# Joined key-tile products, full-height key passes, new slots and later inner weights in an attention and MLP kernel

## Chip, cores and metric

The kernel runs on one core of a Trainium2 chip. The metric is device time in microseconds, a median of several runs; the profile is of one more execution.

## What is computed

The input has 16 batches of 512 rows of 256 numbers. Each batch passes through two layers, with a residual sum around each:

```python
x = x + attention(layernorm(x))      # 8 heads, scores of 128 + 32 numbers, softmax over 512 keys
x = x + mlp(layernorm(x))            # inner width 1024
# attention
c_q, c_kv = h @ W_DQ + b_DQ, h @ W_DKV + b_DKV           # 32 numbers a row
q = [c_q @ W_UQ + b_UQ, c_q @ W_QR + b_QR]; k = [c_kv @ W_UK + b_UK, h @ W_KR + b_KR]
o = softmax(q k^T / sqrt(160)) @ (c_kv @ W_UV + b_UV);   out = o @ W_O + b_O
# mlp
q(W) = clip(round(W / (mean|W| + 1e-5)), -1, 1)
h = relu(y @ q(W1)^T + b1);  out = h @ q(W2)^T + b2
```

## The kernel before

The weights of the key and query side are multiplied into one matrix first, so that a head's keys are made from 64 numbers a row (T2) by the passes G0 and G1 (four heads each) and GB (a bias row for each head). The value side is folded likewise: products run against V, 32 numbers a row, and a matrix M takes the place of W_UV and W_O.

The work is a pipeline over batches, written out by hand for each engine. `steps` runs steps -2 to 17. Step s works on four batches at once: it prepares batch s+2 (layer norm, its transposes X0 and X1, the projection K, the passes G0 and GB), finds the row maxima of batch s+1, computes exponentials and products of batch s, and runs the MLP of batches s-1 and s-2. A step has 32 slots (n = 0 to 31), and each engine goes through the slots in order; every engine has one in-order queue, and semaphores join them.

In slot n TensorE does, in this order: a score pass for batch s (L898, bank `ST[n % 2]`, head and key tile by n), the A task that `TASKS_A` names for n, the key pass m = n + LEAD (L910, bank `MX[m % 2]`), whose row maxima VectorE takes (L694), the F task that `TASKS_F` names, and at some slots the sums and products. A key pass waits until the reduction two before it is done. m from 32 on belongs to batch s+2: that first key pass waits for `ks_in[0]`, that is for everything of that batch's key rows.

- Scores: ScalarE takes the exponential of each score bank (L542, E). GpSimd adds the key tiles 0 to 2 of E into esum (L469).
- `sums` (L866 to L875): 128x32 weights of ones against esum and the last key tile of E; four heads side by side in the columns of the array, full fp32, so each instruction of the program is two of the profile. It runs at slots 16 and 0.
- `product` (L877 to L885): V against one key tile of E, four heads side by side, into bank U. Before, one product at each of slots 5, 9, 13, ... and the last of a group at slot 1.
- `dve_norm` (LT, rec, back, un): VectorE turns the sums round, inverts them and scales U.
- A tasks: X0, X1 (transposes of xln), K (fp32 projection, two outputs through ScalarE and VectorE), G0, G1, GB (two passes each, L945 and L946), V (L949), R (maxima of a batch turned into rows of CQS, L953; it waits for all 32 maxima of the batch, and the next step's scores wait for it).
- F tasks: H0 to H7 (four passes, L980 and L981; relu on ScalarE, copy hh on VectorE L781, rest hl on GpSimd L449), O0, O1 (L968), Y0 to Y3 (16 passes of 256 columns, L989 and L990), T0, T1 (transposes of yln). They share one bank GF, so each waits until the one before it has been read.
- G0 and G1 leave their result in gst: ScalarE writes one half (L600), VectorE the other (L766). SP then issues twelve DMAs from gst into KS (`keys`, L371). GB leaves a row in grow, which SP sends to a scratch tensor in HBM (gscr, L410) and back into KS (`key_rows`, L375); behind the first of the two it issues a load of x (L421), and behind the second one of xln (L387). SP is one in-order queue: keys of G0, output tile 2, gscr, output tile 3, load of x, key rows.
- `V_AT`, `S_AT`, `G_AT` say in which slot VectorE, ScalarE and GpSimd take their part of each task, (n, 0) ahead of the slot's reduction and (n, 1) behind it.
- `other_weights` (step -1): mean of |W1| and |W2| on ScalarE (L501), clipping on VectorE (L645 to L649), turning on TensorE through four banks (L857), copies on ScalarE (L524); and M and battn. The weights lie in the buffers E, esum and x2.

Of the kernel before, what the change touches and what calls it, by code (L numbers as in the profile page):

```python
# [5 lines left out]
F32 = mybir.dt.float32  # L6
# [5 lines left out]
P = 128  # L12
# [12 lines left out]
V_AT = {"LT1": (1, 0), "rec1": (1, 1), "H4": (2, 0), "back1": (2, 0), "un1": (2, 1), "G1": (3, 0),  # L25
# [36 lines left out]
def layer_kernel(nc, x, W_DQ, b_DQ, W_UQ, b_UQ, W_DKV, b_DKV, W_UK, b_UK, W_UV, b_UV, W_QR, b_QR, W_KR, b_KR,  # L62
# [22 lines left out]
    with ctx:  # L85
# [14 lines left out]
        ones32 = sb("ones32", [P, 32])  # L100
        neghalf = sb("neghalf", [P, NT])
# [48 lines left out]
        w1n = Ef[:, 0:2048].rearrange("p (n d) -> p n d", n=NF)  # L150
        w2n = Ef[:, 2048:4096].rearrange("p (n f) -> p n f", n=KD)
        wo = Ef[:, 4096:6144].rearrange("p (h n) -> p h n", h=H)
        wuq = Ef[0:DC, 6144:7168]
        wuk = Ef[0:DC, 7168:8192]
        Sf = esum[:, :, :].rearrange("p h s -> p (h s)")
        wuv = Sf[0:DC, 0:1024]
        LQ = Sf[:, 1024:1288].rearrange("p (h c) -> p h c", h=H)
        RK = Sf[:, 1288:1544].rearrange("p (h c) -> p h c", h=H)
        uvT = Sf[:, 1544:1800].rearrange("p (h c) -> p h c", h=H)
        X0f = x2[0][:, :, :].rearrange("p t d -> p (t d)")  # L160
        AF = X0f[:, 0:GCOLS]
        buv = X0f[:, 264:520].rearrange("p (h c) -> p h c", h=H)
        bsum = X0f[:, 520:776]
        bkT = X0f[:, 776:784]
        bqk = X0f[:, 784:792]
        ones128 = X0f[:, 792:920]
        gsum = X0f[:, 920:922]
        gcol = X0f[:, 922:924]
        grec = X0f[:, 924:926]
        negmagic = X0f[:, 926:927]  # L170
        X1f = x2[1][:, :, :].rearrange("p t d -> p (t d)")
        wqr = X1f[0:DC, 0:256]
        bot = X1f[:, 256:512]
        brow = X1f[0:H, 512:896].rearrange("h (k p) -> h k p", k=3)
        b1row = X1f[0:H, 896:1024]
        wabs = hid[:, :, :].rearrange("p f s -> p (f s)")
        onehot = un[0:H, :, :].rearrange("k g s -> k (g s)").rearrange("k (h p) -> k h p", h=H)

# [7 lines left out]
        TURN = (U, GF, ST[1], ST[0])  # L186
# [5 lines left out]
        w_f1 = sem("w_f1")  # L192
        w_f2 = sem("w_f2")
# [14 lines left out]
        su_pe = sem("su_pe")  # L208
        su_dve = sem("su_dve")
        su_act = sem("su_act")  # L210
# [47 lines left out]
        N_QK, N_QR, N_K, N_F2, N_O = 4, 2, 8, 3, 4  # L258
# [72 lines left out]
        def _(sp):  # L331
# [19 lines left out]
            at = loads(w_f1)  # L351
            at(w1n, W1.rearrange("(n p) d -> p n d", p=P))
# [4 lines left out]
            at = loads(w_f2)  # L357
            at(w2n, W2.rearrange("(n p) f -> p n f", p=P))
            at(b1row, b1.rearrange("(n p) -> n p", p=P))
            at(b2row[:, :], b2.rearrange("(a n) -> a n", a=1).broadcast_to([P, D]))  # L360
# [4 lines left out]
            at(bot, b_O.rearrange("(a n) -> a n", a=1).broadcast_to([P, D]))  # L365

# [16 lines left out]
            def step(st):  # L383
# [29 lines left out]
                if st.sm:  # L413
                    if not st.full and s == 0:
                        sp.wait_ge(su_act, 12)
                        sp.wait_ge(su_dve, 7)
                        sp.wait_ge(su_pe, 12)
                        sp.wait_ge(aw_done, 1)
# [12 lines left out]
        def _(pool):  # L431
# [5 lines left out]
            g.memset(ones128, 1.0).then_inc(cst, 1)  # L437
            g.memset(neghalf[:, :], -0.5).then_inc(o_sent[1], 16)
            g.memset(ones32[:, :], 1.0).then_inc(o_sent[0], 16)
            g.memset(negmagic, -MAGIC).then_inc(cst, 1)  # L440
            for i in range(2):
                g.memset(shift[i][:, :, 0:3 * DC].bitcast(F32), 0.0)
                g.memset(shift[i][:, :, 3 * DC:KM].bitcast(F32), 1.0).then_inc(cst, 1)
            pool.wait_ge(cst, 6)
# [6 lines left out]
            def step(st):  # L451
                s = st.s
                for n in range(SLOTS):
# [566 lines left out]
```

## Time and profile before

| | |
|---|---|
| median of 3 runs | 1064.28 us (1063.12 to 1064.98) |
| the profiled execution | 1064.33 us, span 1062.1 us |
| PE busy | 943.7 us (89%) |
| DVE busy | 714.9 us (67%) |
| ACT busy | 545.7 us (51%) |
| POOL busy | 587.2 us (55%) |
| mean granted clock of TensorE | 0.979 |

The span runs from the first to the last instruction. Matmuls overlap in the array, so a busy TensorE is not one at its peak; the distance of two starts says more than a duration. Steps 2 to 13 are the same work over and over; step 7 is the one read most closely here, from 490.79 us on.

### The profile page before, as it was taken

The page shows a single profiled execution, that of the slowest core. Times are in us where ns is not written, and L with a number is a line of the kernel's source. Part 1 is how long each engine was busy: PE and PEld are TensorE (multiplying, and loading weights), DVE is VectorE, ACT ScalarE, POOL GpSimd, SP SyncE. Part 2 cuts the span into 40 slices and gives each one's busy share as a digit, 9 for nine tenths or more (in the row PEclk, how much of TensorE's full clock was granted, in tenths as well). Part 3 has the DMA queues.
Part 4 walks back from the last instruction along what each step waited for, and adds up shares of the span by engine and source line. Part 5 has one row for each costly group of instructions (what it writes and reads, how often), then busy time and mean ns, then how long its engine had stood idle before and what let it go on. Part 6 is the DMA issues. An engine that isn't in the chain of part 4 may idle for free.

```text
span 1062.1 us, 17255 instructions
## 1 busy us (share of the span) xinstructions
PE 943.7 (89%) x5034; PEld 566.4 (53%) x5034; DVE 714.9 (67%) x1361; ACT 545.7 (51%) x966; POOL 587.2 (55%) x450
## 2 busy tenths in 40 slices
PE   4487899899999989899998989999998989999897
PEld 2154344565656555465555555565655646564566
DVE  2366658767677676867677676767777676764364
ACT  2234446555555555646465555555465555646432
POOL 1003535737486674737576573747576473759550
PEclk9988989999999999999999999999999999999998
DMA  7212212112021213112131312202121311110100
GB/s 180 74 43 63 72 38 72 39 44 77 25 78 48 81 38 86 44 34 76 28 82 43 86 38 66 64 25 77 37 82 38 91 38 46 56 47 2 40 14 27
DMA packets 51927, 59.39 MB, mean 56 GB/s; under 512 B 9920, under 2 KB 37376, under 8 KB 51808
## 3 DMA queue, kind: packets, MB, share of 16 engines
q1 hardware_dynamic: 51872, 58.80, 20.4%
q14 instruction: 39, 0.32, 0.1%
q8 instruction: 16, 0.26, 0.1%
HBM read 21.28 MB, written 8.91 MB: 28 GB/s over the span
## 4 chain that ended last, share of the span: by engine, by line
PE 66%; DVE 16%; issue 6%; ACT 5%; SPq 2%; DMA 2%; POOL 1%; DVEq 0%; ACTq 0%; POOLq 0%
PE bMX L910 9%; PE bST L898 9%; PE bU L883 9%; PE bGF L989 5%; PE bGF L990 5%; PE bGF L980 4%; DVE shift L694 4%; PE bGF L981 3%; PE bL L872 3%; PE bGA L939 3%; PE bL L874 3%; PE bGF L968 3%; DVE hh L781 2%; SPq L371 2%; ACT xln L547 2%
## 5 line engine op out<-in xcount | busy, mean ns | idle before, releaser
L694 DVE TENSOR_REDUCE shift<-bMX 128x1 fp32r<-128x512 f32 x512 | 346.9, 687 | 179.1 <-PE bMX L910 176.0
L542 ACT ACTIVATE E<-bST 128x512 f32<-128x512 f32 x512 | 295.5, 595 | 282.5 <-PE bST L898 271.2
L910 PE MATMUL bMX<-KS,CQX 98*128 98x512 f32 x512 | 232.0, 457 | 35.9 <-DVE shift L694 21.2
L469 POOL TENSOR_TENSOR esum<-E 128x512 f32<-128x512 f32 x128 | 162.9, 1285 | 129.3 <-ACT E L542 127.6
L898 PE MATMUL bST<-CQS,KS 106*128 106x512 f32 x512 | 229.3, 450 | 0.0
L898 PEld LDWEIGHTS bST<-CQS,KS 106*128 106x128 f32 x512 | 97.5, 191 | 147.8 <-issue 70.5
L469 POOL TENSOR_TENSOR esum<-esum,E 128x512 f32<-128x512 f32 x128 | 163.5, 1289 | 22.5 <-ACT E L542 22.5
L449 POOL TENSOR_TENSOR hl<-hid,hh 128x512 fp32r<-128x512 f32 x116 | 152.9, 1328 | 22.3 <-DVE hh L781 22.3
L910 PEld LDWEIGHTS bMX<-KS,CQX 98*128 98x128 f32 x512 | 100.1, 197 | 85.8 <-DVE shift L694 50.6
L472 POOL TENSOR_TENSOR x<-x,b2row 128x1024 f32<-128x1024 f32 x16 | 38.3, 2395 | 191.4 <-ACT yln L555 191.4
L883 PE MATMUL bU<-E,V 128*32 128x512 f32 x1024 | 139.8, 618 | 0.0
L989 PE MATMUL bGF<-w2T,hh 128*128 128x256 f32 x464 | 116.4, 288 | 6.5 <-POOL hl L449 3.3
L612 ACT ACTIVATE hid<-bGF,b1col 128x512 f32<-128x512 f32 x119 | 81.9, 689 | 72.9 <-PE bGF L981 72.8
L990 PE MATMUL bGF<-w2T,hl 128*128 128x256 f32 x464 | 115.9, 287 | 0.0
L781 DVE CAST hh<-hid 128x512 fp32r<-128x512 f32 x128 | 99.5, 777 | 15.0 <-ACT hid L612 15.0
L980 PE MATMUL bGF<-yh,w1T 128*128 128x512 f32 x238 | 98.2, 413 | 12.0 <-DVE yl L778 10.4
L989 PEld LDWEIGHTS bGF<-w2T,hh 128*128 128x128 f32 x464 | 90.4, 195 | 9.3 <-issue 7.7
L981 PE MATMUL bGF<-yl,w1T 128*128 128x512 f32 x238 | 93.9, 395 | 0.0
L990 PEld LDWEIGHTS bGF<-w2T,hl 128*128 128x128 f32 x464 | 90.6, 195 | 2.3
L738 DVE STREAM_TRANSPOSE un<-bL 128x512 f32<-128x512 f32 x32 | 23.0, 718 | 60.6 <-PE bL L874 60.6
L980 PEld LDWEIGHTS bGF<-yh,w1T 128*128 128x128 f32 x238 | 44.9, 189 | 34.8 <-DVE yl L778 14.4
L968 PE MATMUL bGF<-M,un 128*128 128x256 f32 x248 | 59.6, 383 | 1.9 <-DVE un L748 1.6
(157 smaller groups left out, 1076.3 us busy)
## 6 DMA issues: line engine op xcount, KB each, us to landing
KS<-gst SPq DMA_DIRECT2D x384, 64.0 KB
xln<-in_L_attn_h_t SPq DMA_DIRECT2D x16, 512.0 KB, 4.2
x<-in_L_attn_h_t SPq DMA_DIRECT2D x16, 512.0 KB, 3.7
out<-ob SPq DMA_DIRECT2D x64, 128.0 KB, 1.7
CQS<-CQX SPq DMA_DIRECT2D x16, 192.0 KB, 2.5
E<-in_L_ffn_W SPq DMA_DIRECT2D x2, 1024.0 KB, 6.0
E<-in_L_attn_W_O SPq DMA_DIRECT2D x1, 1024.0 KB
gscr<-grow SPq DMA_DIRECT2D x16, 32.0 KB
```

The lines of the kernel that those rows point to most:

```text
L449: g.tensor_tensor(hl[:, f, :], hid[:, f % 4, :], hh[:, f, :], ALU.subtract).then_inc(hl_done, 1)
L469: g.tensor_tensor(esum[:, j, :], first, E[:, kt, j, :], ALU.add).then_inc(es_done, 1)
L542: a.activation(E[:, kt, j, :], ST[n % 2][:, :], ACT.Exp, scale=SCALE).then_inc(e_done, 1)
L694: v.reduce_max(shift[p][:, t, KM + head:KM + head + 1], MX[m % 2][:, :], AX.X).then_inc(mx_done, 1)
L781: v.tensor_copy(hh[:, i, :], hid[:, i % 4, :]).then_inc(hh_done, 1)
L883: last = mm(U[j * DC:(j + 1) * DC, :], V[p][:, kt, :], E[:, kt, j, :], start=(kt == 0), stop=(kt == NT - 1))
L898: mm(ST[n % 2][:, :], KS[st.par][:, gr * G + j, kt * P:(kt + 1) * P], CQS[st.par][:, :], start=True, stop=True).then_inc(st_full, 1)
L910: mm(MX[m % 2][:, :], CQX[p][:, t * P:(t + 1) * P], KS[p][0:KM, head, :], start=True, stop=True).then_inc(mx_full, 1)
L980: mm(bk[:, :], w1T[:, k, f], yh[:, k, :], start=(k == 0), stop=False)
L981: last = mm(bk[:, :], w1T[:, k, f], yl[:, k, :], start=False, stop=(k == KD - 1))
L989: mm(bk[:, 0:D], hh[:, f, q], w2T[:, f, :], start=(f == 0), stop=False)
L990: last = mm(bk[:, 0:D], hl[:, f, q], w2T[:, f, :], start=False, stop=(f == NF - 1))
```

## The change

- `LEAD` goes from 4 to 6: key passes and their reductions run six slots ahead of their step's slot. The first key pass of the next batch is then in slot 26 instead of 28.
- The A tasks, F tasks and the other engines' slots are laid out anew; G0 goes from slot 16 to 18, GB from 18 to 20, R from 30 to 28, V from 3 to 5, H2 and H3 to neighbouring slots.
- The products of key tiles 0 and 1 stand together in slots 8 and 24, those of tiles 2 and 3 directly behind the sums in slots 16 and 0.
- The second pass of G0, G1 and GB (L946) reads all 128 rows of A2 and T2; rows 0 to 63 of A2 are set to zero once.
- What was `other_weights` in step -1 is parted. M and battn stay there (`output_weights`, earlier slots). The MLP's weights are loaded behind the keys of step -1, into hid, yln and x2[1], and measured, clipped, turned (through GF alone, one group of four every second slot) and copied in step 0 (`inner_weights`).
- GpSimd adds battn in slot 1 of the next step instead of slot 29.

```diff
-TASKS_A = {1: "G1", 3: "V", 9: "X0", 11: "X1", 13: "K", 16: "G0", 18: "GB", 30: "R"}
-TASKS_F = {0: "H4", 2: "H5", 4: "H6", 6: "H7", 8: "O0", 10: "O1", 12: "Y0", 14: "Y1", 16: "Y2", 18: "Y3",
-           20: "T0", 22: "T1", 24: "H0", 26: "H1", 28: "H2", 30: "H3"}
-LEAD = 4
+TASKS_A = {1: "G1", 5: "V", 11: "X0", 13: "X1", 15: "K", 18: "G0", 20: "GB", 28: "R"}
+TASKS_F = {2: "H4", 4: "H5", 6: "H6", 8: "H7", 10: "O0", 12: "O1", 14: "Y0", 17: "Y1", 19: "Y2", 21: "Y3",
+           23: "T0", 25: "T1", 26: "H0", 28: "H1", 29: "H2", 30: "H3"}
+LEAD = 6
-V_AT = {"LT1": (1, 0), "rec1": (1, 1), "H4": (2, 0), "back1": (2, 0), "un1": (2, 1), "G1": (3, 0),
-        "ln stats a": (3, 1), "H5": (4, 0), "ln stats b": (4, 1), "H6": (6, 0), "ln nmr": (7, 0), "H7": (8, 0),
-        "O0": (9, 0), "O1": (11, 0), "ln2 stats": (12, 1), "Y0": (13, 1), "K": (14, 0), "Y1": (15, 0),
-        "ln2 nmr": (15, 1), "LT0": (17, 0), "G0": (17, 0), "rec0": (17, 1), "Y2": (17, 1), "back0": (18, 0),
-        "un0": (18, 1), "GB": (19, 0), "Y3": (19, 1), "T0": (21, 0), "T1": (23, 0), "H0": (26, 0), "H1": (28, 0),
-        "H2": (30, 0), "H3": (31, 1)}
-S_AT = {"ln a": 7, "ln b": 8, "ln2 a": 17, "ln2 b": 18}
-G_AT = {"pow": 6, "pow2": 14, "b2": 19, "battn": 29, "H4": 3, "H5": 5, "H6": 7, "H7": 9, "H0": 27, "H1": 29, "H2": 31,
+V_AT = {"LT1": (0, 1), "rec1": (0, 1), "back1": (1, 0), "un1": (1, 1), "G1": (2, 0), "H4": (3, 0),
+        "ln stats a": (4, 1), "H5": (5, 0), "ln stats b": (5, 1), "H6": (7, 0), "ln nmr": (7, 1), "H7": (9, 0),
+        "O0": (11, 0), "O1": (13, 0), "ln2 stats": (13, 1), "Y0": (15, 0), "K": (16, 0), "ln2 nmr": (16, 0),
+        "LT0": (16, 1), "rec0": (16, 1), "back0": (16, 1), "un0": (17, 0), "Y1": (18, 0), "G0": (19, 0), "Y2": (20, 0),
+        "GB": (21, 0), "Y3": (22, 0), "T0": (24, 0), "T1": (26, 0), "H0": (27, 1), "H1": (29, 0), "H2": (30, 0),
+        "H3": (31, 1)}
+S_AT = {"ln a": 8, "ln b": 9, "ln2 a": 18, "ln2 b": 19}
+G_AT = {"battn": 1, "pow": 6, "pow2": 15, "b2": 20, "H4": 4, "H5": 6, "H6": 8, "H7": 10, "H0": 28, "H1": 30, "H2": 31,
...
@@ sync engine
-            at = loads(w_f1)
-            at(w1n, W1.rearrange("(n p) d -> p n d", p=P))
...
+                if not st.full and s == -1:
+                    at = loads(w_f)
+                    at(w1n.rearrange("p (n d) -> p n d", n=NF), W1.rearrange("(n p) d -> p n d", p=P))
+                    for i in range(KD):
+                        at(w2n[i], W2[i * P:(i + 1) * P, :])
...
@@ vector engine, step 0
+            def inner_weights(n):
+                if n == 6:
+                    dve.wait_ge(gsum_full, 1)
...
+                if n == 7:
+                    v.tensor_scalar(w1n, w1n, grec[:, 0:1], -1.0, ALU.mult, ALU.max).then_inc(clip_done, 1)
+                if n == 9:
+                    dve.wait_ge(clip_done, 1)
+                    v.tensor_scalar(w1n, w1n, 1.0, MAGIC, ALU.min, ALU.add).then_inc(clip_done, 1)
+                if n == 11:
+                    for w in w2n:
+                        v.tensor_scalar(w, w, grec[:, 1:2], -1.0, ALU.mult, ALU.max).then_inc(clip_done, 1)
+                if n == 13:
+                    dve.wait_ge(clip_done, 4)
+                    for w in w2n:
+                        v.tensor_scalar(w, w, 1.0, MAGIC, ALU.min, ALU.add).then_inc(clip_done, 1)
...
@@ tensor engine, step 0
+                i = n // 2 - 7
+                if n % 2 == 0 and 0 <= i < 8:
+                    pe.wait_ge(clip_done, 2 if i < 4 else 6)
+                    wait(pe, turn_done, i)
+                    for j in range(4):
...
+                        last = tr(GF[:, j * P:(j + 1) * P], src, ident[:, :])
+                    last.then_inc(turn_full, 1)
...
@@ tensor engine, step
                     if n == 0 and st.out:
                         sums(s - 1, 1)
+                        product(s - 1, 1 - st.par, 1, 2)
+                        product(s - 1, 1 - st.par, 1, 3)
                     if n == 16 and st.sm:
                         sums(s, 0)
-                    if n == 1 and st.out:
-                        product(s - 1, 1 - st.par, 1, NT - 1)
-                    if n >= 5 and n % 4 == 1 and st.sm:
-                        product(s, st.par, (n - 5) // 16, (n - 5) // 4 % NT)
+                        product(s, st.par, 0, 2)
+                        product(s, st.par, 0, 3)
+                    if n in (8, 24) and st.sm:
+                        product(s, st.par, n // 16, 0)
+                        product(s, st.par, n // 16, 1)
...
@@ tensor engine, G tasks
                     mm(GA[:, :], A1[:, c:c + P], T2[:, :], start=True, stop=False)
-                    last = mm(GA[:, :], A2[W:2 * W, c:c + P], T2[W:2 * W, :], start=False, stop=True)
+                    last = mm(GA[:, :], A2[:, c:c + P], T2[:, :], start=False, stop=True)
```

## Rows read from the trace of the kernel before

**Rows 1.** Page, part 2: TensorE's granted clock in 40 equal slices.

```profile
PEclk9988989999999999999999999999999999999998
```

**Rows 2.** Windows: length; busy time of PE, PEld, DVE, ACT, POOL; clock, DMA share, GB/s.

```profile
485.53:524.66 39.13, 36.07 (x191) 22.04 (x190) 30.11 (x60) 21.50 (x39) 26.64 (x21) 1.00 0.11 29
524.66:545.89 21.23, 20.02 (x118) 11.81 (x116) 13.59 (x25) 11.77 (x22) 10.90 (x8) 1.00 0.39 107
490.79:508.10 17.31, 15.21 (x75) 7.79 (x74) 14.46 (x29) 8.98 (x16) 11.94 (x10) 1.00 0.20 51
...
907.89:1062.10 154.21, 137.00 (x786) 91.42 (x784) 85.20 (x158) 69.59 (x122) 86.11 (x63) 0.97 0.09 28
84.94:131.32 46.38, 36.87 (x151) 16.60 (x151) 30.17 (x53) 23.48 (x42) 21.09 (x18) 0.87 0.24 63
131.32:183.50 52.18, 48.88 (x218) 24.66 (x219) 35.91 (x72) 28.09 (x51) 25.26 (x19) 0.88 0.21 56
```

**Rows 3.** Timeline, TensorE: start, length, line, operation, tiles, rows by columns, count.

```profile
481.77 0.39 PE L898 MATMUL bST<-CQS,KS 106*128 106x512 f32 x1
482.00 0.39 PE L910 MATMUL bMX<-KS,CQX 98*128 98x512 f32 x1
482.32 1.06 PE L883 MATMUL bU<-E,V 128*32 128x512 f32 x8
...
483.66 0.40 PE L910 MATMUL bMX<-KS,CQX 98*128 98x512 f32 x1
...
492.41 1.06 PE L872 MATMUL bL<-esum,ones 128*32 128x512 f32 x8
493.29 1.04 PE L874 MATMUL bL<-E,ones 128*32 128x512 f32 x8
...
524.66 0.40 PE L945 MATMUL bGA<-T,A 128*128 128x512 f32 x1
525.00 0.50 PE L946 MATMUL bGA<-T,A 64*128 64x512 f32 x1
525.43 0.50 PE L910 MATMUL bMX<-KS,CQX 98*128 98x512 f32 x1
525.77 0.28 PE L989 MATMUL bGF<-w2T,hh 128*128 128x256 f32 x1
```

**Rows 4.** Chain of waits, step 0 and into step 2: start, length, what.

```profile
127.48 3.80 DMA KS<-gscr
...
238.37 1.85 DMA gscr<-grow
240.23 3.90 DMA KS<-gscr
...
244.25 0.50 PE bMX L910
```

**Rows 5.** Timeline, all engines, steady step: G0's end, its sends, the key rows.

```profile
530.40 0.71 DVE L766 SCALAR_TENSOR_TENSOR gst<-bGA,bG,gst 128x512 fp32r<-128x512 f32 x1
...
530.66 1.08 ACT L555 ACTIVATE yln<-x,nmr,rstd 128x256 f32<-128x256 f32 x2
...
531.14 7.49 SPq L371 DMA_DIRECT2D KS<-gst  x12
...
541.33 0.26 SPq L375 DMA_DIRECT2D KS<-gscr  x1
```

**Rows 6.** Windows of step 0: a gap of TensorE, and the time behind it.

```profile
127.80:131.30 3.50, 0.00 (x0) 0.00 (x0) 0.36 (x1) 0.60 (x1) 3.50 (x4) 0.78 0.88 267
131.30:137.00 5.70, 5.67 (x19) 2.90 (x20) 1.63 (x3) 1.80 (x4) 2.24 (x1) 0.54 0.01 4
```

**Rows 7.** Timeline: the longest gap of the steady step; by line: VectorE's H copies.

```profile
506.46 0.50 PE L910 MATMUL bMX<-KS,CQX 98*128 98x512 f32 x1 [1.05 <-DVE shift L694]
...
L781 DVE CAST hh<-hid 128x512 fp32r<-128x512 f32 x8 | 6.4, 802 | 0.0
```

**Rows 8.** Timeline, VectorE, step -1: the second half of the second clipping.

```profile
70.04 1.23 DVE L649 TENSOR_SCALAR E<-E 128x2048 f32<-128x2048 f32 x1
```

More of the change, by code:

```diff
@@ L100, in layer_kernel @@
         ones32 = sb("ones32", [P, 32])
+        ones128 = sb("ones128", [P, P])
+        wsum = sb("wsum", [P, 8])
         neghalf = sb("neghalf", [P, NT])
@@ L179, in layer_kernel @@
+        w2n = [w[:, :, :].rearrange("p t d -> p (t d)") for w in (yln, x2[1])]
+        gsum, gcol, grec, negmagic = wsum[:, 0:2], wsum[:, 2:4], wsum[:, 4:6], wsum[:, 6:7]
         tq = bank[0][:, 0:H * DC].rearrange("p (h c) -> p h c", h=H)
@@ L191, in layer_kernel @@
         w_o = sem("w_o")
[L192 to L193 removed]
+        w_f = sem("w_f")
         cst = sem("cst")
@@ L207, in layer_kernel @@
         aw_done = sem("aw_done")
-        su_pe = sem("su_pe")
-        su_dve = sem("su_dve")
-        su_act = sem("su_act")
+        uv_turned = sem("uv_turned")
+        uv_done = sem("uv_done")
+        b1_turned = sem("b1_turned")
+        b1_done = sem("b1_done")
+        m_full = sem("m_full")
+        m_done = sem("m_done")
+        ba_full = sem("ba_full")
+        ba_done = sem("ba_done")
+        abs_done = sem("abs_done")
+        gsum_full = sem("gsum_full")
+        scale_done = sem("scale_done")
+        clip_done = sem("clip_done")
+        turn_full = sem("turn_full")
+        turn_done = sem("turn_done")
         x_in = sem("x_in")
@@ L413, in step @@
                 if st.sm:
[L414 to L418, printed above, removed]
+                    if not st.full and s == 1:
+                        sp.wait_ge(turn_done, 8)
                     if st.ffn:
@@ L453, in step @@
                 for n in range(SLOTS):
+                    if st.out and n == G_AT["battn"]:
+                        pool.wait_ge(xr_in, s * 16)
+                        g.tensor_tensor(x2[1 - st.par][:, :, :], x2[1 - st.par][:, :, :],
+                                        battn[:, None, :].broadcast_to([P, NT, D]), ALU.add).then_inc(xb_done, 1)
                     if st.a and n == G_AT["pow"]:
@@ new lines, in output_weights @@
+            def output_weights(n):
+                if n == 6:
+                    act.wait_ge(uv_turned, 1)
+                    a.activation(uvT, tv, ACT.Copy)
+                    a.activation(buv, tbv[:, :, None].broadcast_to([P, H, DC]), ACT.Copy).then_inc(uv_done, 1)
+                if n == 10:
+                    act.wait_ge(m_full, 1)
+                    a.activation(M[:, :, :].rearrange("p g d -> p (g d)"), ST[0][:, :], ACT.Copy)
+                    a.activation(bsum, ST[1][:, 0:D], ACT.Copy, scale=1.0 / DC).then_inc(m_done, 1)
@@ new lines, in inner_weights @@
+            def inner_weights(n):
+                if n == 0:
+                    act.wait_ge(w_f, 16 * N_F)
+                    a.activation(hh[:, 0:4, :].rearrange("p f s -> p (f s)"), w1n, ACT.Abs,
+                                 accum_out=gsum[:, 0:1]).then_inc(abs_done, 1)
+                if n == 2:
+                    a.activation(hh[:, 4:6, :].rearrange("p f s -> p (f s)"), w2n[0], ACT.Abs,
+                                 accum_out=gsum[:, 1:2]).then_inc(abs_done, 1)
+                    a.activation(hh[:, 6:8, :].rearrange("p f s -> p (f s)"), w2n[1], ACT.Abs,
+                                 accum_out=wsum[:, 7:8]).then_inc(abs_done, 1)
+                i = n // 2 - 7
+                if n % 2 == 1 and 0 <= i < 8:
+                    act.wait_ge(turn_full, i + 1)
+                    if i < 4:
+                        dst = w1T[:, i // 2, (i % 2) * 512:(i % 2 + 1) * 512]
+                    else:
+                        dst = w2T[:, 2 * (i - 4):2 * (i - 4) + 2, :].rearrange("p n d -> p (n d)")
+                    a.activation(dst, GF[:, :], ACT.Identity, bias=negmagic).then_inc(turn_done, 1)
@@ L567, in step @@
                     if not st.full and s == -1:
-                        other_weights(n)
+                        output_weights(n)
+                    if not st.full and s == 0:
+                        inner_weights(n)
             def act_a_task(st, task, n):
@@ L699, in step @@
                     if not st.full and s == -1:
-                        other_weights(n)
+                        output_weights(n)
+                    if not st.full and s == 0:
+                        inner_weights(n)
             def dve_task(st, task):
```

184 lines of the change are left out of this document (69 added, 115 removed).

## Prediction

> **What bounds the kernel now.** The order of reading was: page, clock, stages, one steady step instruction by instruction, and last the chain of waits. The page shows TensorE's granted clock below full in the first sixth of the span and near its end, and full between [rows 1]. So the kernel is a long steady part with a ragged start. The steady part repeats every 60.36 us; I cut it where the change cuts it, at the first key pass (L910) of the next batch and at the pass G0 (L945/L946), because between them lies a round trip through the DMA queue. Stretch 1, from the first key pass to G0, takes 39.13 us, in which TensorE is busy 36.07 and VectorE 30.11; stretch 2, from G0 to the next first key pass, takes 21.23 us with TensorE busy 20.02 [rows 2]. TensorE sets the pace, busy 92% and 94%; VectorE follows with 77% in stretch 1. The timeline of TensorE shows where its time leaks [rows 3]: ordinary passes follow each other every 0.23 us, but around products (L883, 128x32 weights) and around the 64-row pass (L946) the starts are further apart. The chain of waits shows a second thing that the busy shares hide: in the first full step the key rows landed 0.12 us before the key pass that needs them [rows 4]. The round trip is nearly as long as its cover already.
>
> **Products and sums side by side.** From a key pass at 482.00 to the next at 483.66 there are 1.66 us; without the product two ordinary passes would take 0.46, so a product alone costs 1.20 us [rows 3]. Where a second 128x32 group follows directly (L874 behind L872) it costs 493.29 - 492.41 = 0.88 [rows 3]. Each joint that falls away is worth 0.31 us. A batch has ten such groups, standing singly; the new order has four blocks, so six joints go: 1.86 us a step. A product now also waits for the exponentials of slot 7 and 23, one slot old; at one pair of passes and an H task (4 x 0.23) ahead of it, about 1.4 us for a 0.6 us activation, I cost that wait at nothing, at most 0.3.
>
> **Padded key passes.** The clean place is 524.66 to 525.77: three distances where the ordinary 0.23 would give 0.70; they take 1.11, so the 64-row pass costs 0.41 over an ordinary one [rows 3]. There are three a step: 1.23 us. No row shows this pass at 128 rows, but the key and score passes of 98 and 106 rows follow each other at 0.23; bounds 0 and 0.41 saved, taken 0.41. A rule of the Trainium skill speaks against the padding: TensorEngine Tiling (Array Packing), section Theoretical Speedup, has a contraction of 64 rows or fewer gain up to 2x from row tiling. By it the narrow form would be the one to keep, and this term would be zero or a loss; the row shows the lone narrow pass paying instead.
>
> So TensorE's own work falls by about 3.1 us a step. By that alone the period would be 57.3.
>
> **New slots and LEAD 6.** Stretch 1 used to run from slot 28 to slot 16; it now runs from slot 26 (26 + 6 = 32 is the first key pass of the next batch) to slot 18. What enters: four more slots of one score and one key pass, 4 x 0.47 = 1.87; H0 and H1, eight passes, 1.86; the products and sums now in it are blocks of four, two and four groups, at 0.88 each and 0.32 for the ends of a block 3.84 + 2.08 + 3.84 = 9.76, against one pair of sums and five lone products, 2.08 + 5 x 1.20 = 8.08, so +1.68; G1 padded, -0.41. Sum +5.0: 44.1 us, with its stalls as before. VectorE gains four reductions (0.69), H0 and H1 (0.80 each by [rows 7]) and the normalisation of one group, about 6.7, and comes to 36.8 us of 44.1, 83% where it was 77%; so I expect the idle time of this stretch (39.13 - 36.07 = 3.1 now) to stay, not to shrink: V waits less (slot 5 instead of 3), H2 and H3 in neighbouring slots and the key passes of slots 4 to 8 wait more.
>
> Stretch 2 keeps slots 18 to 26: eight pairs of passes 3.7, G0 and GB 0.9, Y2 and Y3 (16 passes each of half the columns, so 0.12 apart) 3.8, one block of products 2.1, T0 and T1 0.8 (an estimate, four short transposes each): 11.3 us of cover in place of 21.2. Under it lies the round trip. G0's pass to the end of VectorE's gst: at least 2.4 (two passes and the way through the array 0.7, then the same 128x512 elements on ScalarE and on VectorE, 0.7 each by the 0.71 of gst [rows 5], and issue); ScalarE now has the first half of ln2 (1.08 [rows 5]) ahead of it in slot 18, so 3.3. End of gst (530.40 + 0.71) to the issue of the key rows (541.33): 10.2 us, twelve DMA issues in 7.5 and the trip over gscr, all in SP's queue in that order and untouched by the change [rows 5]. Landing: 3.90 us in the first full step [rows 4], 3.80 in step 0, where it ends the gap of [rows 6], and about 2 at best, as the same view has 1.85 for the transfer to gscr [rows 4]; taken 3.5, since a 512 KB load of x stands ahead in every full step. Sum 17.0, bounds 14.7 and 17.4. TensorE arrives after 11.3 and stands for about 5 us at the first key pass; the scores, H0 and the rest of slot 26 stand behind it in its queue, VectorE and ScalarE run dry. The trip is thus no longer covered, and its cover was the four slots that LEAD and the later G0 take away. The Trainium skill, DMA: Bandwidth & Descriptors, section Anatomy of one DMA, has a fixed part of about 2.0 us, nearly constant (for DMAs issued by GpSimd). By it the trip would be 15.5 and the final time some 20 us lower; the 3.90 decides for the longer one.
>
> Period without the clock: 44.1 + 17.0 = 61.1 us.
>
> **The clock.** In step 0 TensorE stood 3.50 us for the same transfer; in the 5.70 us behind it the granted clock was 0.54, the lower level (1.2 GHz) for most of them [rows 6]. In the steady step its longest gap is 1.05 us [rows 7] and the clock stays at 1.00 [rows 2]. A 5 us gap in each step will bring the fall each time; 4 to 5 us of passes at half speed cost 2 to 2.5, less what H2 and H3 would have waited: 2.1. Period 63.2, +2.8 a step, 12 steps from 183.50 to 907.89 [rows 2]: +34.
>
> **Start and end.** Steps 0 and 1 took 46.38 and 52.18 us between first key passes [rows 2]. Their cover in stretch 2 lacks the Y tasks (and in step 0 T too), about 8 us against 17; they also get the added slots, and step 0 the clipping of the inner weights on VectorE (four operations of about 1.2 [rows 8], six in the new form, some 3 us on the path), 32 transposes and 8 copies, which fall into waiting time. Estimate +6 and +4. In step -1 the work that leaves looks large, but the first key pass there waits for the same round trip: only the second clipping, two such operations, stands ahead of gst on VectorE [rows 8]. Worth 2.5 us, bounds 0 and 5; what is late next is the trip. The end gets six remaining slots instead of four and the clock's 2.1, and loses twelve joints (3.7): +0.5. The battn addition of GpSimd moves to slot 1, nine slots ahead of O0: nothing, and the length of one addition if that cover were gone.
>
> Sum: 34 + 10 - 2.5 + 0.5 = +42 us on the profiled execution of 1064.33, which is the median within 0.05: **1106 us**.
>
> **Rivals.** (B) The trip is late, but the clock holds or its fall is hidden behind VectorE: 61.1 a step, 12 x 0.7 + 8 - 3 = +14: 1078. For it: VectorE is near its limit in stretch 1. Against: in the gap of 3.50 us the clock fell before the gap ended, to a mean of 0.78 [rows 6]. (C) Faster: TensorE's savings carry through. With the trip at 14.7 and stretch 1 at 42 the period is 57, the total -12 x 3.4 + 8 = -33: 1031, and in between up to 1062; it decides where both stretches together come below 59.7. For it: 3.1 us a step are really gone, and I can be wrong on the stalls by 2 us. Against: cover of 11.3 is below even the short trip. (D) A second fall of the clock: VectorE holds back the key passes of slots 4 to 8, where three H tasks, the transposes of un and the statistics stand; three gaps of 0.6 to 2 us in 8 would bring half clock over the block of products: +2.5 in 14 steps: 1141. For it: 14.46 us of VectorE's work in 17.31 us at that part of the step already [rows 2]. (E) The change doesn't do what it says: the distances of [rows 3] belong to the waits for weights and not to the change of shape, and stay: 1106 + 35, as D.
>
> **Chances.** Forecast 0.43 (1090 to 1120), B 0.22, C 0.20, D 0.12, E 0.03. The range 1050 to 1136 leaves out the lower half of C and the outer part of D and E, under 2 in 10. A measurement of this kernel tells 0.2% from no change: slower by more 0.77 (the forecast, B, D, E, less 0.03 of B's edge), within 0.2% 0.04, faster 0.19.
>
> **What would show it.** Right: the first key pass of each batch is the longest gap of TensorE, released by the DMA of the key rows, 4 to 6 us, followed by a half-clock window; six of ten distances around 128x32 groups at 0.88; L946 at 0.23. Wrong: that gap under 3 us, the period below 60.4, or a full clock throughout.

## The result, and the profile after

| | before | after |
|---|---|---|
| median of four runs each (us) | 1063.92 (1063.12 to 1064.98) | 1130.72 (1123.21 to 1135.38) |
| ratio, 95% interval | | 1.0621 [1.0561, 1.0680] |
| profiled execution, and its span (us) | 1064.33, 1062.1 | 1123.21, 1121.1 |
| full step, first key pass to first key pass, mean of 12 (us) | 60.37 | 63.96 |

The changed kernel is 6.2% slower. The profiled execution is the fastest of its four runs, 7.5 us under their median, so what is read from the trace explains 59 us of the 67.

The page of the changed kernel: the clock, the chain and the costliest key-pass group. The key pass L910 is L932 now, the score pass L920, a product L905, the sums L894 and L896, G's two passes L972 and L973.

```profile
PEclk9566888998989899898989989898989989899999
...
PE 55%; SPq 12%; DVE 10%; DMA 8%; ACT 7%; issue 7%; POOL 1%; ACTq 0%; DVEq 0%; POOLq 0%
...
L932 PE MATMUL bMX<-KS,CQX 98*128 98x512 f32 x512 | 241.6, 477 | 121.9 <-DMA KS<-gscr 83.6
```

Where [rows 1] had full clock through the whole steady part, every second or third slice of this one has a dip: something happens once a step. The chain runs through SP's queue and DMAs for a fifth of the span, and key passes waited 83.6 us for key rows.

Windows of one full step, cut as in [rows 2] (length; busy time of PE, PEld, DVE, ACT, POOL; clock, DMA share, GB/s): stretch 1, stretch 2, the time behind the gap, and below them the tail and steps 0 and 1.

```profile
512.91:561.12 48.21, 45.17 (x230) 28.72 (x231) 33.88 (x69) 23.23 (x42) 26.07 (x20) 0.90 0.11 32
561.12:577.88 16.76, 11.63 (x78) 8.70 (x76) 9.14 (x15) 8.99 (x17) 11.04 (x8) 0.97 0.42 115
...
577.88:584.20 6.32, 6.32 (x18) 5.16 (x19) 3.41 (x4) 2.37 (x4) 2.02 (x2) 0.55 0.16 55
...
961.92:1121.06 159.14, 137.37 (x795) 95.99 (x795) 84.40 (x158) 69.15 (x123) 85.53 (x62) 0.97 0.09 27
84.35:138.92 54.57, 41.76 (x177) 23.68 (x177) 37.27 (x60) 29.34 (x52) 21.65 (x16) 0.78 0.23 61
138.92:194.36 55.44, 47.09 (x218) 25.77 (x218) 36.53 (x71) 28.27 (x53) 26.02 (x20) 0.87 0.18 45
```

Stretch 2 is shorter than before by 4.5 us, but TensorE works only 11.63 of its 16.76; stretch 1 is longer by 9.1. Behind the gap the clock is 0.55, the lower level (1.2 GHz) for nearly all of 6.3 us.

The chain of waits through stretch 2 of that step shows what its length is made of.

```profile
561.83 0.47 ACT yln L560
562.37 0.42 issue
562.80 0.68 ACT gst L607
563.50 0.76 DVE gst L783
564.28 0.53 SPq L371
...
571.19 0.59 SPq L371
572.03 0.37 SPq L380
572.61 1.83 DMA gscr<-grow
574.46 3.30 DMA KS<-gscr
577.76 0.12 issue
577.88 0.79 PE bMX L932
```

G0's two passes start at 561.12. ScalarE's yln and gst and VectorE's gst take until 564.26, twelve issues until 571.8, the trip over gscr 1.83 and the landing 3.30. Compare [rows 4]: in the kernel before, the chain of waits went over the key rows at the start, in step 0 and into step 2, and in no later step.

The timeline of TensorE, the end of stretch 2 and two blocks of products and sums.

```profile
539.62 3.39 PE L905 MATMUL bU<-E,V 128*32 128x512 f32 x16
...
554.51 0.39 PE L932 MATMUL bMX<-KS,CQX 98*128 98x512 f32 x1
554.83 1.07 PE L894 MATMUL bL<-esum,ones 128*32 128x512 f32 x8
555.72 1.04 PE L896 MATMUL bL<-E,ones 128*32 128x512 f32 x8
556.57 1.90 PE L905 MATMUL bU<-E,V 128*32 128x512 f32 x16
558.40 0.50 PE L920 MATMUL bST<-CQS,KS 106*128 106x512 f32 x1
...
561.12 0.40 PE L972 MATMUL bGA<-T,A 128*128 128x512 f32 x1
561.36 0.40 PE L973 MATMUL bGA<-T,A 128*128 128x512 f32 x1
561.59 0.39 PE L932 MATMUL bMX<-KS,CQX 98*128 98x512 f32 x1
561.82 0.39 PE L920 MATMUL bST<-CQS,KS 106*128 106x512 f32 x1
...
572.27 0.48 PE L920 MATMUL bST<-CQS,KS 106*128 106x512 f32 x1
577.88 0.79 PE L932 MATMUL bMX<-KS,CQX 98*128 98x512 f32 x1 [5.13 <-DMA KS<-gscr]
```

Three readings. From G0's first pass over the padded one and the key pass to the score pass behind them (561.82) it is 0.70, where the same three distances took 1.11 in [rows 3]. The block of four groups takes 558.40 - 554.51 = 3.89 from key pass to score pass, where 3.84 and one ordinary distance of 0.23, together 4.07, were worked out. And the block at 539.62 takes 3.39 where the same sixteen matmuls at 556.57 take 1.90: there the clock was down a second time in the step, 26 us after the gap. Of the twelve full steps six show this second fall; stretch 1 is 48.2 to 48.4 us in them and 45.7 to 47.0 (46.4 on average) in the other six.

The sum over the whole span, intervals between first key passes: up to the first one -0.6, step 0 +8.2, step 1 +3.3, twelve full steps 12 x 3.60 = +43.2, tail +4.9: +59.0, which is the difference of the spans.

### The profile page after: what moved, and what is told of

Read it like the earlier page. It is cut to its first block, busy times and chain, and to the rows that moved or that the text cites. A ratio compares the mean times of both kernels' runs of the same rounds, so it can differ in the third digit from the quotient of the medians.

```text
span 1121.1 us, 17278 instructions
## 1 busy us (share of the span) xinstructions
PE 938.4 (84%) x5036; PEld 612.5 (55%) x5036; DVE 711.4 (63%) x1363; ACT 530.7 (47%) x968; POOL 583.4 (52%) x451
## 4 chain that ended last, share of the span: by engine, by line
PE 55%; SPq 12%; DVE 10%; DMA 8%; ACT 7%; issue 7%; POOL 1%; ACTq 0%; DVEq 0%; POOLq 0%
SPq L371 11%; PE bU L905 8%; PE bMX L932 7%; PE bST L920 6%; PE bGF L1007 5%; PE bGF L995 5%; PE bGF L1008 4%; DMA KS<-gscr 4%; DVE shift L709 4%; PE bGF L1016 3%; ACT hid L619 3%; PE bL L894 3%; PE bGF L1017 3%; DMA gscr<-grow 3%; PE bGA L966 3%
## 5 line engine op out<-in xcount | busy, mean ns | idle before, releaser
L932 PE MATMUL bMX<-KS,CQX 98*128 98x512 f32 x512 | 241.6, 477 | 121.9 <-DMA KS<-gscr 83.6
L920 PE MATMUL bST<-CQS,KS 106*128 106x512 f32 x512 | 226.7, 447 | 1.9 <-ACT E L547 1.8
L932 PEld LDWEIGHTS bMX<-KS,CQX 98*128 98x128 f32 x512 | 105.9, 208 | 178.5 <-issue 68.5
L920 PEld LDWEIGHTS bST<-CQS,KS 106*128 106x128 f32 x512 | 102.5, 201 | 75.5 <-issue 57.4
L905 PE MATMUL bU<-E,V 128*32 128x512 f32 x1024 | 132.8, 639 | 0.0
L798 DVE CAST hh<-hid 128x512 fp32r<-128x512 f32 x128 | 95.7, 747 | 56.5 <-ACT hid L619 54.7
L1007 PE MATMUL bGF<-yh,w1T 128*128 128x512 f32 x238 | 107.6, 452 | 18.0 <-ACT hid L619 13.8
L1008 PE MATMUL bGF<-yl,w1T 128*128 128x512 f32 x238 | 103.4, 434 | 0.0
L1007 PEld LDWEIGHTS bGF<-yh,w1T 128*128 128x128 f32 x238 | 51.1, 215 | 42.1 <-ACT hid L619 28.3
L905 PEld LDWEIGHTS bU<-E,V 128*32 128x32 f32 x1024 | 31.8, 115 | 75.0 <-issue 68.8
L1008 PEld LDWEIGHTS bGF<-yl,w1T 128*128 128x128 f32 x238 | 50.8, 214 | 11.2
```

The lines of the kernel that those rows point to most:

```text
L905: last = mm(U[j * DC:(j + 1) * DC, :], V[p][:, kt, :], E[:, kt, j, :], start=(kt == 0), stop=(kt == NT - 1))
L920: mm(ST[n % 2][:, :], KS[st.par][:, gr * G + j, kt * P:(kt + 1) * P], CQS[st.par][:, :], start=True, stop=True).then_inc(st_full, 1)
L932: mm(MX[m % 2][:, :], CQX[p][:, t * P:(t + 1) * P], KS[p][0:KM, head, :], start=True, stop=True).then_inc(mx_full, 1)
L1007: mm(bk[:, :], w1T[:, k, f], yh[:, k, :], start=(k == 0), stop=False)
L1008: last = mm(bk[:, :], w1T[:, k, f], yl[:, k, :], start=False, stop=(k == KD - 1))
```

## Experiments

Unless said otherwise a ratio is to the kernel before on the same chip, and "a step" is the mean of the full steps in the profile, with its stretches 1 and 2. The runs with joins alone, padding alone, both, and GB first with LEAD 4 are from one chip, where the kernel before took 1063.19 us; the others are from a second one, where it took 1064.43 and 1065.22. A difference of two runs across these chips can be off by 1 or 2 us for that reason alone.

**One number undone: LEAD back to 4.** Everything else is the changed kernel.

```diff
-LEAD = 6
+LEAD = 4
```

> The changed kernel with LEAD back at 4 and nothing else: the first key pass of the next batch stands in slot 28 again. Theory (uncovered trip of the keys, then half clock): the cover from G0 to that pass grows by two pairs of passes, H0 and R, about 2.2 us, and the gap of TensorE at that pass falls from 5.0 to 2.5 to 3 us; the sum of the two stretches falls from 64.0 to 61 to 62.5 us, total about 1095 to 1105. Rival (VectorE sets the pace of the new slots): its work is the same, so the time stays within 5 us of 1131.

Measured 1059.02 us, 0.9949 [0.9932, 0.9967]; a step 59.65 = 42.72 + 16.92. This is 72 us under the changed kernel and slightly under the kernel before. The timeline of TensorE at the first key pass of a full step:

```profile
546.20 0.49 PE L932 MATMUL bMX<-KS,CQX 98*128 98x512 f32 x1 [0.99 <-DMA KS<-gscr]
```

Windows of the step that ends there (columns as above), stretches 1 and 2:

```profile
487.38:529.32 41.94, 38.92 (x219) 24.50 (x220) 31.17 (x66) 20.84 (x38) 24.76 (x19) 1.00 0.12 33
529.32:546.20 16.88, 14.31 (x89) 10.51 (x88) 10.95 (x18) 11.23 (x21) 12.43 (x10) 1.00 0.43 114
```

Stretch 2 is the same 16.9 us, since the round trip sets it; but TensorE has 14.31 us of work in it and not 11.63, the gap at the key pass is 0.99 and not 5.13, and in this step the clock stays. It doesn't in every step: the gap is 0.7 to 1.9 us in the twelve full steps, and behind it the clock still fell in six of them (0.50 from 605.80 to 609.20, for one). I had expected a gap of 2.5 to 3 and 1095 to 1105 us: the size was missed, the direction not. The whole loss of the changed kernel hangs on two slots of work that LEAD takes from under the trip.

**A shorter trip, LEAD 6 kept.** SP issues four DMAs of the key rows in place of twelve; two thirds of them stay constant.

```diff
-        N_KS = 3 * G + 1
+        N_KS = G + 1
...
-                    for k in range(3):
+                    for k in range(1):
```

> The changed kernel with four key transfers for each group of heads in place of twelve; two thirds of each head's key rows stay at a constant, so the output is not the reference's, and four memsets ahead of the start cost about 10 us once. Theory: eight issues of 0.63 us leave the trip (16.6 to about 11.6 us), which is the length of its cover (11.3), the gap at the first key pass vanishes, the clock stays at 1.00 in the full steps, and the period falls from 64.0 to 56.5 to 58. Rival (VectorE): the period falls by less than 2 us, since the waits move to the reductions. Rival (the clock falls for another reason): the gap goes but the half-clock stretches stay.

Measured 1037.23 us, 0.9737 [0.9708, 0.9767]; a step 57.99 = 45.98 + 12.01, the gap at the key pass at most 0.8. Here TensorE's own work sets stretch 2: the cover of 11.3 us, worked out ahead, is about 11.6. The timeline of SP's queue in stretch 2:

```profile
524.57 2.43 SPq L371 DMA_DIRECT2D KS<-gst  x4
...
529.68 0.27 SPq L375 DMA_DIRECT2D KS<-gscr  x1
```

The timeline of TensorE, the first key pass behind it:

```profile
533.29 0.49 PE L934 MATMUL bMX<-KS,CQX 98*128 98x512 f32 x1 [0.25 <-DMA KS<-gscr]
```

Five microseconds fewer of SP's issues close the gap; 2.7 us more of cover (14.31 against 11.63) nearly does. Both edits attack the same wait from its two ends, and both all but remove it.

Here the first fall of the clock is gone, but the second one isn't. TensorE's timeline and a window behind it, 23 us after the first key pass of the step that starts at 475.45:

```profile
498.44 0.55 PE L934 MATMUL bMX<-KS,CQX 98*128 98x512 f32 x1 [1.16 <-DVE shift L709]
...
498.78:502.20 3.42, 3.42 (x13) 1.39 (x15) 2.29 (x4) 1.66 (x3) 3.42 (x4) 0.50 0.00 0
```

In nine of the twelve full steps of this run the clock falls there, 23.3 to 24.7 us after the first key pass, directly behind the key passes of slots 4 to 8, which wait 0.54, 0.22 and 1.16 us for VectorE.

**The clock alone.** The trip stays late; 22 passes whose result nobody uses run ahead of the wait for the key rows, so TensorE doesn't stand.

```diff
                         if t == 0 and head % G == 0:
+                            if m == SLOTS:
+                                wait(pe, ga_free, a_index(st, "GB") + 1)
+                                for _ in range(22):
+                                    mm(GA[:, :], A1[:, H:H + P], T2[:, :], start=True, stop=True)
                             pe.wait_ge(ks_in[head // G], (b + 1) * N_KS * 16)
```

> The changed kernel with 22 more passes of 128x512 (results unused) on TensorE ahead of the wait for the key rows: TensorE works through the gap instead of standing still, 22 x 0.23 = 5.1 us, and the wait for the keys still ends last. Theory: the granted clock stays at 1.00 through the full steps, the trip stays at 16.6 us, and the stretch behind the first key pass loses the 2 to 3.5 us that half clock cost; period 61 to 62, total about 1095 to 1105. If the fall of the clock costs nothing: 1131 as before.

Measured 1091.19 us, 1.0262 [1.0227, 1.0297]; a step 61.59 = 44.62 + 16.97. Windows of a step, and of a short time in the next one:

```profile
440.75:485.13 44.38, 41.14 (x231) 26.42 (x231) 33.70 (x69) 23.25 (x42) 26.07 (x20) 1.00 0.13 35
485.13:501.71 16.58, 16.58 (x99) 12.77 (x98) 9.12 (x15) 8.99 (x17) 11.14 (x8) 1.00 0.41 114
...
524.52:527.93 3.41, 3.41 (x13) 1.54 (x16) 2.28 (x5) 1.66 (x3) 3.41 (x4) 0.50 0.33 80
```

With the late trip but full clock, stretch 1 is 44.4 in this step, and 44.3 on average in the nine full steps whose clock stays at 1.00. In the six steps of the changed kernel without a second fall it is 46.4. So the half-clock time behind the gap costs 2.1 us a step. The whole difference of the two kernels is larger, 63.96 - 61.59 = 2.4 us a step and 39.5 us in all (1130.72 to 1091.19), since second falls became fewer too.

They didn't vanish. VectorE's waits at slots 4 to 8 stand in every step as in the changed kernel (0.54, 0.24 and 1.17 us in the step above). Behind them the clock stays at 1.00 in nine of the twelve full steps and falls in three, as in the last row above, 23 us after the first key pass at 501.71; stretch 1 is 1.3 us longer in those three. Together with the run of four sends (nine of twelve, with no gap over 0.8 us at the first key pass) this says that the second fall doesn't need the first gap. It stands behind VectorE's waits each time. No run takes these waits away and keeps the rest, so that they bring the fall is likely, not shown; why it comes in some steps and not in others stays open.

**The old slots under the new products.** The changed kernel with the slot tables and the LEAD of before (the addition of battn at slot 1).

```diff
-TASKS_A = {1: "G1", 5: "V", 11: "X0", 13: "X1", 15: "K", 18: "G0", 20: "GB", 28: "R"}
+TASKS_A = {1: "G1", 3: "V", 9: "X0", 11: "X1", 13: "K", 16: "G0", 18: "GB", 30: "R"}
...
-LEAD = 6
+LEAD = 4
```

> The changed kernel with the slots and the LEAD of the kernel before (joined products, padded passes and inner weights in step 0 stay; battn stays at slot 1). Theory: the parts on TensorE are worth what their rows say, the loss is that of the slots alone: period 57.5 to 58.5, a gap of at most 1 us at the first key pass, full clock; total 1025 to 1040. Rival (joined blocks or weights in step 0 are the cause of the loss): 1064 or more.

Measured 1103.83 us, 1.0372 [1.0341, 1.0403]; a step 62.95 = 40.08 + 22.88. A clear miss: the round trip is covered again and costs nothing, and still the kernel is 39 us slower than before. The two edits that should save 3.1 us a step sit in it. So at least one of them doesn't, or another part of the kernel costs more.

**Each edit of the passes alone, on the kernel before.** Joined products; the padded pass; both.

```diff
                         sums(s - 1, 1)
+                        product(s - 1, 1 - st.par, 1, 2)
+                        product(s - 1, 1 - st.par, 1, 3)
                     if n == 16 and st.sm:
                         sums(s, 0)
+                        product(s, st.par, 0, 2)
+                        product(s, st.par, 0, 3)
+                    if n in (8, 24) and st.sm:
+                        product(s, st.par, n // 16, 0)
+                        product(s, st.par, n // 16, 1)
...
-                    last = mm(GA[:, :], A2[W:2 * W, c:c + P], T2[W:2 * W, :], start=False, stop=True)
+                    last = mm(GA[:, :], A2[:, c:c + P], T2[:, :], start=False, stop=True)
```

> The kernel before with the products joined alone (old slots, LEAD 4, 64-row pass, weights in step -1). The prediction's price: six joints of 0.31 us, 1.9 us a step, period 58.5, total about 1038. Theory from the run on old slots with all other parts (63.0 a step): in the block of four groups of 3.8 us VectorE and ScalarE get no new bank and stand 2 us each, and the key passes behind it wait for them; period 61 to 63, total 1075 to 1100. If the loss there came from battn in slot 1 or from the inner weights in step 0, this kernel shows the prediction's price.

> The kernel before with the 128-row pass alone. The row's price: 0.41 us three times a step, period 59.1, total about 1045 to 1048. If G0, G1 and GB stand where VectorE or the trip of the keys ends last, part of it is given back as waits: 1050 to 1060. If the distance does not belong to the 64 rows: 1064.

> The kernel before with joined products and the 128-row pass. Theory (starved VectorE behind the joined block): 61 to 63 a step, as the run on old slots, total 1070 to 1100, and what that run had on top of it is the price of battn in slot 1 and of the weights in step 0. Rival (parts add up at their prices): 1020.

| | median | ratio | a step |
|---|---|---|---|
| joins alone | 1138.65 | 1.0682 [1.0648, 1.0717] | 66.04 = 42.76 + 23.28 |
| padding alone | 1048.23 | 0.9853 [0.9824, 0.9881] | 59.16 = 38.72 + 20.44 |
| both | 1122.00 | 1.0561 [1.0535, 1.0588] | 64.80 = 41.92 + 22.87 |

Padding saves 1.2 us a step, as costed from [rows 3]. The Trainium skill, TensorEngine Tiling (Array Packing), section Theoretical Speedup, has contractions of up to 64 rows gain up to 2x from row tiling, where the array is split into tiles that work side by side. Here the second tile has nothing to do, and for such a lone 64-row pass between full-height ones the runs decide for the padding.

The joins cost 5.7 us a step on the old slots, where the prediction priced them at -1.86; the loss is larger than the 1075 to 1100 written down before the run, too. The timeline of TensorE in the run with both, at the block of slot 0:

```profile
510.68 0.50 PE L911 MATMUL bMX<-KS,CQX 98*128 98x512 f32 x1 [1.62 <-DVE shift L695]
512.73 1.94 PE L873 MATMUL bL<-esum,ones 128*32 128x512 f32 x8
514.44 1.11 PE L875 MATMUL bL<-E,ones 128*32 128x512 f32 x8
515.37 1.89 PE L884 MATMUL bU<-E,V 128*32 128x512 f32 x16
```

The timeline of VectorE around it:

```profile
507.39 2.63 DVE L782 CAST hh<-hid 128x512 fp32r<-128x512 f32 x1
...
515.62 0.72 DVE L739 STREAM_TRANSPOSE un<-bL 128x512 f32<-128x512 f32 x1 [2.35 <-PE bL L875]
518.44 0.69 DVE L695 TENSOR_REDUCE shift<-bMX 128x1 fp32r<-128x512 f32 x1 [2.10 <-PE bMX L911]
...
519.21 0.36 DVE L782 CAST hh<-hid 128x512 fp32r<-128x512 f32 x1
```

And that of GpSimd, beside the first of these lines:

```profile
507.37 2.37 POOL L477 TENSOR_TENSOR x<-x,battn 128x1024 f32<-128x1024 f32 x1
```

The copy at 507.39 lasts as long as the addition beside it, and TensorE waits 1.62 us for the reduction behind that copy. Then TensorE works through the block, 4.5 us from 512.73, and VectorE stands 2.35 and 2.10 us; it can't make up for that later. My reading, which these rows suggest and no run takes apart: a lone product of 1.2 us fits into VectorE's slack between two key passes, and a block of four doesn't. Stretches 1 and 2 of that step:

```profile
504.27:546.58 42.31, 35.41 (x183) 23.07 (x183) 32.25 (x60) 20.04 (x37) 26.64 (x21) 0.96 0.10 27
546.58:569.43 22.85, 20.13 (x125) 12.27 (x123) 14.45 (x25) 12.26 (x24) 10.82 (x8) 1.00 0.36 100
```

In stretch 1 TensorE is idle 42.3 - 35.4 = 6.9 us instead of 3.1 [rows 2]. The clock has a part in it too: it stands at 0.50 from 511.17 to 514.58, which is why the eight matmuls at 512.73 take 1.94 us where they took 1.06 in [rows 3]. It falls once in each of the twelve full steps of this run, and in none of the kernel before or of the run with padding alone. Against a step of padding alone (59.19 us, TensorE busy 54.86) this one has 5.3 us more idle time and 0.7 us more busy time, although the joins should take 1.9 us of busy time away. So most of the loss are waits, and the 3.4 us at half clock, worth some 1.7 us of passes (an estimate), take back most of what the joins save.

**A gentler join: pairs only.** The kernel before with padding, and products in pairs at slots 1, 9, 17 and 25.

```diff
+                    if n in (9, 25) and st.sm:
+                        product(s, st.par, n // 16, 0)
+                        product(s, st.par, n // 16, 1)
```

> The kernel before with the 128-row pass and products in pairs that stand apart from the sums (slots 9, 17, 25 and 1): no block longer than 2.1 us. Theory (a block of 3.8 us holds back VectorE and ScalarE, two groups do not): four joints of 0.31 are gained, 1.2 us a step, less what the lone products covered; period 58 to 60, total 1033 to 1060. If joining as such is what costs on these slots: 1080 or more.

Measured 1073.23 us, 1.0064 [1.0044, 1.0084]; a step 61.22, 2.1 more than with padding alone, though the run without pairs is from the other chip. Missed as well: even pairs cost where the slots were laid out for lone products.

**GpSimd's addition at slot 1.** The kernel before with padding.

```diff
-G_AT = {..., "battn": 29, ...}
+G_AT = {..., "battn": 1, ...}
```

> The kernel before with the 128-row pass and the addition of battn on GpSimd at slot 1 of the next step instead of slot 29. On old slots with joins this addition stood beside VectorE's copy hh, which then took 2.6 us instead of 0.4 to 0.8, and a key pass waited for VectorE behind it. Theory: the copy gets shorter, but in the unjoined order no key pass of that place waits, so little moves: period 58.7 to 59.2, total 1040 to 1048. If the addition is costly there too: 57.5 to 58.5, total 1025 to 1038.

Measured 1048.73 us, 0.9852 [0.9826, 0.9877]; padding alone gave 0.9853. Moving it costs and brings nothing with lone products. With joined ones on the old slots the run with the new place (62.95 a step) is 1.85 shorter than the run without (64.80). Those two differ in the place of the weights of step 0 too, so that this is the addition's doing is likely, not shown.

**The remaining lever: GB ahead of G0.** The changed kernel with LEAD 4, GB in slot 17, its row sent ahead of the twelve sends, so that the trip over gscr runs beside them. Then the same with LEAD 6, and the same with LEAD 4 and lone products.

```diff
-TASKS_A = {..., 15: "K", 18: "G0", 20: "GB", 28: "R"}
+TASKS_A = {..., 15: "K", 17: "GB", 18: "G0", 28: "R"}
...
+                    sp.dma_start(gscr[st.par].rearrange("a h s -> h a s"), grow[:, :, :].bitcast(F32)).then_inc(g_sent, 16)
+                if st.ffn:
```

> The changed kernel with LEAD 4 and GB ahead of G0 (slots 17 and 18), so that the trip over gscr runs under the twelve sends; ln2's two halves and b2 one slot later. Theory: the trip falls by about 2.5 us (the wait for gscr and ln2 ahead of G0's copy) and is covered; against LEAD 4 alone (59.6 a step, gap 1.0) a period of 58 to 59 and a full clock, total 1035 to 1050. Rival (the gap at the first key pass is only where VectorE's lateness shows): no better than 1059.

> The changed kernel with its LEAD of 6 and GB ahead of G0. Theory (cover against trip): the trip without the wait for gscr and without ln2 ahead is about 13.5 to 14.5 us, the cover up to slot 26 still 11.3: a gap of 2 to 3 us is left, sometimes with half clock behind it; period 60 to 62, total 1075 to 1095, against 58.2 and 1044 with LEAD 4. If LEAD itself is harmless: 1044 to 1050.

> The run with GB first and LEAD 4, but products standing singly again at their old slots. Theory from the old slots (joins cost 5.6 us a step there): the new slots are laid out for the joins, so that here the joins are worth their price: six joints, 1.86 us a step, period 60 and total about 1070. Rival (joined blocks starve VectorE wherever they stand): the lone products are as good or better, 1044 or less.

| | median | ratio | a step |
|---|---|---|---|
| GB first, LEAD 4 | 1044.17 | 0.9825 [0.9804, 0.9845] | 58.33 |
| GB first, LEAD 6 | 1122.92 | 1.0544 [1.0523, 1.0566] | 63.56 |
| GB first, LEAD 4, lone products | 1062.32 | 0.9981 [0.9967, 0.9995] | 59.77 |

The first has the lowest median of the runs that do all of the work (the one with four sends, 1037.23, leaves transfers out). It is 1.75% under the kernel before. Padding alone, at 1048.23 and 0.9853 [0.9824, 0.9881], isn't told from it: the intervals overlap. SP's timeline in one of its steps:

```profile
522.57 0.29 SPq L408 DMA_DIRECT2D gscr<-grow  x1
...
524.88 7.50 SPq L371 DMA_DIRECT2D KS<-gst  x12
...
534.32 0.27 SPq L375 DMA_DIRECT2D KS<-gscr  x1
```

Windows of that step, cut at GB's first pass:

```profile
479.96:519.51 39.55, 36.46 (x201) 22.22 (x201) 31.03 (x63) 20.85 (x38) 26.07 (x21) 1.00 0.13 36
519.51:537.90 18.39, 16.81 (x107) 12.72 (x106) 12.89 (x22) 11.49 (x21) 10.94 (x8) 1.00 0.38 103
```

TensorE's busy time in a step is 36.46 + 16.81 = 53.27, against 56.09 before [rows 2], both at full clock: 2.8 us less, where 3.1 was worked out. With LEAD 6 the same kernel has a gap at the key pass again, 3.9 to 6.0 us where 2 to 3 was expected, and loses 79 us, where 1075 to 1095 was written down. TensorE's timeline at the first key pass of a step:

```profile
515.07 0.79 PE L933 MATMUL bMX<-KS,CQX 98*128 98x512 f32 x1 [3.89 <-DMA KS<-gscr]
```

And on the new slots the joins bring 18 us, 1.4 a step (1062.32 to 1044.17, across the two chips; 17 us by the ratios): the same edit that costs 74 us on the old ones (1048.23 to 1122.00).

## Why the prediction was right, and where it was off

The forecast was 1106 us in 1050 to 1136; 1130.72 lies in the range, on the side forecast, 25 us above the point.

- **Price of the padded pass**, 0.41 each: right; 1.2 us a step by itself.
- **Price of the joins**, 1.86 a step: as a saving of TensorE's time nearly right (with padding 2.8 of 3.1). As a saving of the kernel's time this is the step that failed where it was taken as true for any order of the work: 1.4 on the new slots (measured at LEAD 4 with GB first; no run takes the joins out of the changed kernel itself), and 5.7 lost on the old ones. The prediction charged the wait of the products but neither that a block holds back the reductions that VectorE owes, which is my reading above, nor that the clock can fall in a kernel where it had stood at 1.00. On the new slots the joins do bring time, so the forecast was hurt little by it; a reader who took the term alone to another schedule would be.
- **The uncovered round trip**, 17.0 over 11.3, a gap of about 5: right. 16.6 on average, 11.6 of work, gaps of 4.7 to 5.8, released by the key rows' DMA. The runs at LEAD 4 and with four sends show the cause from both ends. The landing was 3.30 where 3.5 was taken. The Trainium skill, DMA: Bandwidth & Descriptors, section Anatomy of one DMA, has a fixed part of about 2.0 us for DMAs that GpSimd issues; SP issues these two. gscr<-grow at 1.83 agrees, the landing of the key rows at 3.30 doesn't.
- **Stretch 1 without the clock**, 44.1: right; 44.3 with the gap filled, with 3.2 us of idle time of TensorE (44.38 - 41.14) where 3.1 was taken. VectorE's share was not: its work came to 33.70 us and not 36.8, so it gained 3.6 where 6.7 was summed up.
- **The clock's fall**, +2.1 a step: right, 46.4 - 44.3 = 2.1. What the sum lacked is the second fall, which was rival D: held apart as a case of its own with 0.12, it came beside the forecast and not in place of it, in half of the full steps. There it costs 48.2 - 46.4 = 1.8 us (2.5 was written down), 0.9 a step on average. The forecast gave it nothing, and this is the term that failed in the steady part. D's place is right, behind VectorE's waits at slots 4 to 8; they are 0.53, 0.22 and 1.17 us where 0.6 to 2 was written down. The period adds up as 44.3 + 16.6 + 2.1 + 0.9 = 63.9, against 44.1 + 17.0 + 2.1 = 63.2: a trip shorter by 0.4 hides part of the second fall, and 9 us are left over twelve steps.
- **Start and end.** Step 0 +8.2 (forecast +6), step 1 +3.3 (+4), before step 0 -0.6 (-2.5), tail +4.9 (+0.5). The tail is the larger miss. Its twelve joints fell away, yet TensorE's busy time stayed, 137.37 against 137.00 [rows 2], and its idle time grew by 4.6 us. The clock isn't what grew, as it is 0.97 in both tails. By TensorE's waits there, those for ScalarE's relu rose from 1.5 to 4.5 us and those for VectorE's yl from 3.0 to 4.3, and 2.7 us ahead of the sums are new; why was not tried. The start's -2.5 was lost to the trip: the first key pass there waits for key rows too, as its bound of 0 had it.
- These make 17 us (9 + 1.5 + 1.9 + 4.4) on the profiled execution; the other 7.5 is the distance of that execution from the median.
- **Rivals.** B (the clock holds) fell: the run with the filled gap is what B would have looked like, 1091. C (faster) fell in this kernel; at LEAD 4 the kernel is faster, by 0.5% as it stands and by 1.75% with GB first. E fell: the distances around the blocks changed as priced.

## What to carry to other kernels

When work is moved across the stages of a pipeline, write down for each DMA chain its length and the engine work that lies under it, before and after: here the trip took about 20.6 us before (16.7 from G0's first pass at 524.66 to the issue of the key rows at 541.33 [rows 3, rows 5], and 3.90 for the landing as in [rows 4]: an estimate) and 16.8 after, while its cover went from 21.2 to 11.6, and that, not any instruction's price, decided. A gap of TensorE costs its own length and then the half-clock time behind it, 2.1 us for each 5 us gap here; short waits of 0.2 to 1.2 us close together had a fall behind them in some steps as well. Grouping small matmuls saves TensorE's time but makes one long turn of several short ones; it pays only where the engine that depends on the passes in between has slack, so it should be priced in the schedule it will stand in.

## What the runs showed of the hardware

- A second fall of the clock over a block that then took 3.39 us instead of 1.90, with no gap over 1.2 us in the 10 us ahead of it: in six of twelve full steps behind gaps of 5 us at the first key pass, in three of twelve with that gap filled, and in nine of twelve where the gap was at most 0.8 us. The three waits ahead of it were the same in all of these steps (0.5, 0.2 and 1.2 us).
- VectorE's 128x512 copy hh takes 0.36 us with no addition of GpSimd beside its start (519.21; the next begins at 519.65) and 2.63 when an addition of GpSimd started 0.02 us ahead of it (507.37, ended 509.74; the copy ended at 510.02). The mean over all 128 was 0.78 us in the kernel before and 1.22 with both edits. The Trainium skill, SBUF — State Buffer, section SBUF: two separate sides, has VectorE and GpSimd hold a shared port pair as an exclusive lock for a whole instruction, on VectorE's side where its operation runs in a 2-port mode or reads two SBUF inputs. The copy that ends 0.28 us after the addition agrees with such a lock; in which mode the copy runs no run here shows.
